# The experts' down-projection: high and low output weights side by side in one product of 512 columns

## The chip, the core and the metric

The kernel runs on one core of one Trainium2 chip. The metric is the device time of one execution in microseconds (us); the median of the runs shown is compared. The engines are TensorE (matrix products, in the profile PE, its loads of the stationary operand PEld), VectorE (DVE), ScalarE (ACT), GpSimd (POOL) and SyncE (SP, which issues DMAs).

## The reference

64 images, each 36 patches with a class token and 32 text tokens, make 64 x 69 = 4416 tokens of 256 channels. They pass an attention layer, a ternary feed-forward layer, a state-space layer, and at last a layer of 8 experts, each token going to its two best experts if these have room:

```python
x = inputs.reshape(G, S, Mm)
logits = jnp.einsum('GSM,ME->GSE', x, router_w)
...
dispatch, combine = _gating_top2(logits, C)
expert_inputs = jnp.einsum('GSEC,GSM->EGCM', dispatch, x)
layer_w0 = jnp.einsum('EGCM,EMH->EGCH', expert_inputs, w0_kernel)
layer_w1 = jnp.einsum('EGCM,EMH->EGCH', expert_inputs, w1_kernel)
hidden = jax.nn.gelu(layer_w0, approximate=True) * layer_w1
expert_outputs = jnp.einsum('EGCH,EHM->EGCM', hidden, wo_kernel)
out = jnp.einsum('EGCM,GSEC->GSM', expert_outputs, combine)
```

There are G = 8 groups, E = 8 experts and C = 140 slots per group and expert, so 1120 slots per expert; M = 256 channels and H = 1368 hidden units.

## The kernel before

Each engine has its own instruction stream, written out by hand, and the streams meet in counting semaphores. A float32 factor is split for TensorE into a high part (a ScalarE copy that rounds to the product's input type, fp32r) and a low part (a VectorE subtraction, what the rounding left). A product of two factors is three products into one PSUM accumulation: high x high, high x low, low x high.

The part of interest begins at about 634 us. Eight experts follow one another (a loop over e), each in three chunks j of 374, 374 and 372 slots; q = 3e + j counts the chunks. Within a chunk:

- **Up-projection.** The hidden units are cut into 11 row blocks (NH; ten of 128, the last of 88). For each block i, TensorE makes 12 products of 374 (372) columns, lines 514 to 516, into S or R in turn. ScalarE takes the gelu (gl, line 997), VectorE the product with the second half (hm, line 1329), ScalarE the high part (mhi, line 988) and VectorE the low part (mlo, line 1323). In chunk 0 both also split the output weights (wohi, line 1004, and wolo, line 1335), in chunk 2 the next expert's up weights (lines 923 and 1232).
- **Between.** TensorE transposes the next chunk's rows (line 764, into X); ScalarE and VectorE split them (gxhi, gxlo, line 1308), and VectorE copies each row's gate and token number (lines 1301 and 1302).
- **Down-projection.** The chunk's slots are cut into three tiles t of up to 125 slots (124 or 125). For each tile, TensorE runs over the 11 row blocks and makes three products a block, lines 801 to 803: stationary is mhi or mlo of the tile's slots, moving are the 256 columns of wohi or wolo. All 33 products of a tile accumulate into 256 columns of one bank of O; tiles 0 and 2 use the first bank, tile 1 the second. So tile 2 waits (semaphore y_sb) until tile 0's result was taken out.
- **Eviction.** ScalarE scales a tile's result by the gates into ys[t] (line 1018), having waited until the scatter of the chunk before out of ys[t] has landed. POOL then scatters ys[t] with an indirect DMA that adds to the output (line 1458).

What is queued around the change: on TensorE the next chunk's up-projection follows at once; on ScalarE the next chunk's first gl stands behind the third eviction; on VectorE the next chunk's first hm stands behind the copies of the metadata. The first product of block i + 2 waits until hm of block i was made, since it reuses its PSUM bank.

Of the kernel before, what the change touches and what calls it, by code (L numbers as in the profile page):

```python
# [21 lines left out]
F32 = mybir.dt.float32  # L22
F32R = mybir.dt.float32r
BF16 = mybir.dt.bfloat16
U32 = mybir.dt.uint32
ALU = mybir.AluOpType
ACT = mybir.ActivationFunctionType
AX = mybir.AxisListType.X

P = 128  # L30
# [4 lines left out]
D = 256  # L35
# [21 lines left out]
NH = len(HT)  # L57
# [4 lines left out]
ST = 3  # L62
# [11 lines left out]
def slot_tiles(n):  # L74

    a = -(-n // ST)
    return [(0, a), (a, a), (2 * a, n - 2 * a)]


SMAX = slot_tiles(NC)[0][1]  # L80


def fixed(c):
    return isinstance(c, int)


def fusion_kernel(nc, patches, txt, cls, pos0, pos, tok_b, w_patch, w_k, w_q, w_vT, w_p, b_k, b_q, b_v, b_p,
                  rot_cos, rot_sin, mask, w1T, b1, w2T, b2, b_wT, c_wT, log_a, d_param, w_r,
                  w0, w1, wo, ident, upper, tokno, slotbase, revno, out):
    ctx = ExitStack()  # L90
    with ctx:  # L91
# [3 lines left out]
        def sbuf(stack, name, shape, dt=F32):  # L95
            return stack.enter_context(nc.sbuf_tensor(name, shape, dt))
# [127 lines left out]
        assert 4 * 4 * KD * H <= 4 * NTILE * D, "w0 and w1, split before the rows are dispatched, fit in the place of h"  # L224
        whi = sbuf(ctx, "whi", [P, 2 * KD, H], F32R)
        wlo = sbuf(ctx, "wlo", [P, 2 * KD, H], F32R)
        wohi = sbuf(ctx, "wohi", [P, NH, D], F32R)
        wolo = sbuf(ctx, "wolo", [P, NH, D], F32R)
        gxhi = [sbuf(ctx, f"gxhi{j}", [P, KD, NC], F32R) for j in range(NJ)]
        gxlo = [sbuf(ctx, f"gxlo{j}", [P, KD, NC], F32R) for j in range(NJ)]  # L230
        gr = [sbuf(ctx, f"gr{j}", [SMAX, ST, ROW]) for j in range(NJ)]
# [3 lines left out]
        hm = [sbuf(ctx, f"hm{i}", [P, NC]) for i in range(2)]  # L235
        mhi = sbuf(ctx, "mhi", [P, NH, NC], F32R)
        mlo = sbuf(ctx, "mlo", [P, NH, NC], F32R)
        ys = [sbuf(ctx, f"ys{i}", [SMAX, D]) for i in range(ST)]


# [22 lines left out]
        h_out rbn_done rmv_done rve_done rrs_done rmn_done rnb_done rxn_done rows_done rxT_done rx_done  # L263
        lg_ps lg_taken tno_done rt rt_act rt_pe scattered0 scattered1 scattered2 xz_done
        w_load wo_load w_hi w_lo wo_hi wo_lo row0 row1 row2 gx_ps gx_hi gx_lo meta
        up_ps gl_done hm_done mhi_done mlo_done y_ps y_sb added0 added1 added2""".split()
        s = {n: sem(n) for n in names}
        scattered = [s["scattered0"], s["scattered1"], s["scattered2"]]
        added = [s["added0"], s["added1"], s["added2"]]
# [4 lines left out]
        def stand_alone(e):  # L274

            e.sem_inc(s["passed"], 1)
# [243 lines left out]
        def _(pe):  # L520
# [250 lines left out]

            def expert(e, last):
                for j, (_, n) in enumerate(CHUNKS):
                    q = e * NJ + j
                    pe.wait_ge(s["gx_lo"], q + 1)
                    for i, (h0, hn) in enumerate(HT):
                        if j == 0:
                            pe.wait_ge(s["w_lo"], e * NH + i + 1)

                        pe.wait_ge(s["hm_done"], q * NH + (NH + i - 1 if i else NH))  # L780
                        for w in range(2):
                            for k in range(KD):
                                ins = mm3(banks((S, R)[i % 2], n, hn)[:, w, :], whi[:, w * KD + k, h0:h0 + hn],
                                          wlo[:, w * KD + k, h0:h0 + hn], gxhi[j][:, k, 0:n], gxlo[j][:, k, 0:n],
                                          k == 0, k == KD - 1)
                        ins.then_inc(s["up_ps"], 1)
                    if j < NJ - 1:
                        gx_transpose(e, j + 1, False)
                    elif not last:
                        gx_transpose(e + 1, 0, False)  # L790
                    for t, (a0, a) in enumerate(slot_tiles(n)):

                        pe.wait_ge(s["y_sb"], q * ST + (ST, ST - 1, ST + 1)[t])
                        o = O[0:a, (t % 2) * 512:(t % 2) * 512 + D]
                        for i, (h0, hn) in enumerate(HT):
                            if t == 0:
                                pe.wait_ge(s["mlo_done"], q * NH + i + 2)
                                if j == 0:
                                    pe.wait_ge(s["wo_lo"], e * NH + i + 1)
                            lh, ll = mhi[0:hn, i, a0:a0 + a], mlo[0:hn, i, a0:a0 + a]  # L800
                            nc.tensor.matmul(o, lh, wohi[0:hn, i, :], start=i == 0, stop=False)  # L801
                            nc.tensor.matmul(o, lh, wolo[0:hn, i, :], start=False, stop=False)  # L802
                            ins = nc.tensor.matmul(o, ll, wohi[0:hn, i, :], start=False, stop=i == NH - 1)  # L803
                        ins.then_inc(s["y_ps"], 1)

            with pe.Fori(0, E - 1) as e:
# [5 lines left out]
        def _(act):  # L812
# [167 lines left out]

            def expert(e, last):
                for j, (_, n) in enumerate(CHUNKS):
                    q = e * NJ + j

                    def hidden_hi(i):
                        hn = HT[i][1]
                        act.wait_ge(s["hm_done"], q * NH + i + 1 + NH)
                        nc.scalar.activation(mhi[0:hn, i, 0:n], hm[i % 2][0:hn, 0:n], ACT.Copy).then_inc(s["mhi_done"], 1)  # L988

                    if j == 0:  # L990
                        act.wait_ge(s["wo_load"], e * 32 + 32)
                    if j == NJ - 1 and not last:
                        act.wait_ge(s["w_load"], e * 32 + 64)
                    for i, (h0, hn) in enumerate(HT):
                        act.wait_ge(s["up_ps"], q * NH + i + 1)
                        act.wait_ge(s["hm_done"], q * NH + i - 1 + NH)
                        nc.scalar.activation(gl[i % 2][0:hn, 0:n], banks((S, R)[i % 2], n, hn)[:, 0, :],  # L997
                                             ACT.Gelu_apprx_tanh).then_inc(s["gl_done"], 1)
                        if i == 0:
                            act.wait_ge(s["y_ps"], q * ST + 1)  # L1000
                        if i:
                            hidden_hi(i - 1)
                        if j == 0:
                            nc.scalar.activation(wohi[0:hn, i, :], wost[0:hn, i, :], ACT.Copy).then_inc(s["wo_hi"], 1)
                        if j == NJ - 1 and not last:
                            split_w(e + 1, i)
                    hidden_hi(NH - 1)
                    if not (last and j == NJ - 1):
                        nn = CHUNKS[(j + 1) % NJ][1]
                        act.wait_ge(s["gx_ps"], q + 2)  # L1010
                        nc.scalar.activation(gxhi[(j + 1) % NJ][:, :, 0:nn], banks(X, nn), ACT.Copy).then_inc(s["gx_hi"], 1)
                    for t, (a0, a) in enumerate(slot_tiles(n)):
                        act.wait_ge(s["y_ps"], q * ST + t + 2)
                        act.wait_ge(s["meta"], q + 1)

                        if not (fixed(q) and q == 0):
                            act.wait_ge(added[t], q * 16)
                        nc.scalar.activation(ys[t][0:a, :], O[0:a, (t % 2) * 512:(t % 2) * 512 + D], ACT.Copy,  # L1018
                                             scale=gate[j][0:a, t:t + 1]).then_inc(s["y_sb"], 1)

            expert(0, False)
            with act.Fori(1, E - 1) as e:
# [5 lines left out]
        def _(dve):  # L1028
# [287 lines left out]
            def expert(e, last):  # L1316
                for j, (_, n) in enumerate(CHUNKS):
                    q = e * NJ + j

                    def hidden_lo(i):  # L1320
                        hn = HT[i][1]
                        dve.wait_ge(s["mhi_done"], q * NH + i + 1)
                        nc.vector.tensor_tensor(mlo[0:hn, i, 0:n], hm[i % 2][0:hn, 0:n], mhi[0:hn, i, 0:n].bitcast(F32),  # L1323
                                                ALU.subtract).then_inc(s["mlo_done"], 1)

                    for i, (h0, hn) in enumerate(HT):
                        dve.wait_ge(s["mlo_done"], q * NH + max(i, 1))
                        dve.wait_ge(s["gl_done"], q * NH + i + 1)
                        nc.vector.tensor_tensor(hm[i % 2][0:hn, 0:n], gl[i % 2][0:hn, 0:n],  # L1329
                                                banks((S, R)[i % 2], n, hn)[:, 1, :], ALU.mult).then_inc(s["hm_done"], 1)  # L1330
                        if i:
                            hidden_lo(i - 1)
                        if j == 0:
                            dve.wait_ge(s["wo_hi"], e * NH + i + 1)
                            nc.vector.tensor_tensor(wolo[0:hn, i, :], wost[0:hn, i, :], wohi[0:hn, i, :].bitcast(F32),
                                                    ALU.subtract).then_inc(s["wo_lo"], 1)
                        if j == NJ - 1 and not last:
                            split_w(e + 1, i)
                    hidden_lo(NH - 1)
                    if j < NJ - 1:  # L1340
                        gx_split(j + 1, q + 1)
                        take_meta(e, j + 1)
                    elif not last:
                        gx_split(0, q + 1)
                        take_meta(e + 1, 0)

            expert(0, False)
            with dve.Fori(1, E - 1) as e:
# [171 lines left out]
```

## Time and profile before

| | |
|---|---|
| median of 3 runs | 1479.71 us (1478.43 to 1480.52) |
| the profiled execution | 1480.82 us |
| its span, first to last instruction | 1479.0 us |
| TensorE busy | 1344.5 us, 9638 products |
| VectorE busy | 797.8 us |
| ScalarE busy | 716.4 us |
| GpSimd busy | 465.4 us |
| mean granted clock of TensorE | 0.949 |

The profile is that of one execution. Busy time of an engine is the time in which at least one of its instructions ran; products on TensorE overlap, so the sum of their durations is more than that. The granted clock is given as a share of the full one.

### The profile page before, as it was taken

How to read it: one execution, taken by the hardware profiler on the slowest of the kernel's cores; microseconds unless marked ns; L12 is line 12 of the kernel's file. 1: busy time of each engine (PE TensorE's matmuls, PEld its weight loads, DVE VectorE, ACT ScalarE, POOL GpSimd, SP SyncE). 2: the span in 40 equal slices, each digit the busy share in tenths (PEclk: the TensorE clock that was granted, in tenths of full speed). 3: DMA queues.
4: the chain of work that ended last, by engine and by line, in shares of the span. 5: the costliest groups of instructions: out<-in, count | busy, mean ns of one | idle time of the engine just before them, and what ended most of it. 6: DMA issues, size and time to landing. Idle time of an engine off the chain costs nothing.

```text
span 1479.0 us, 28330 instructions
## 1 busy us (share of the span) xinstructions
PE 1344.5 (91%) x9638; PEld 1316.3 (89%) x9638; DVE 797.8 (54%) x2015; ACT 716.4 (48%) x1561; POOL 465.4 (31%) x526
## 2 busy tenths in 40 slices
PE   6889998999977766299999999999999999999997
PEld 6879998899976665299999999999999999999997
DVE  3478887577767865543543544544435435435432
ACT  3545555788857644343443444434435434434432
POOL 0156776111113677782121111111111112121211
PEclk9999999899999766599999999999999999999999
DMA  8940000200001122225142041030041130230000
GB/s 287 243 101 0 0 0 25 91 1 0 1 0 40 52 54 66 61 57 171 13 121 48 9 137 30 11 136 12 1 146 20 14 135 12 70 87 9 11 10 11
DMA packets 89092, 84.72 MB, mean 57 GB/s; under 512 B 39844, under 2 KB 80224, under 8 KB 88784
## 3 DMA queue, kind: packets, MB, share of 16 engines
q1 hardware_dynamic: 44496, 70.86, 15.1%
q0 software_dynamic: 44544, 13.22, 6.1%
q8 instruction: 26, 0.43, 0.1%
q14 instruction: 26, 0.21, 0.0%
HBM read 56.84 MB, written 32.56 MB: 60 GB/s over the span
## 4 chain that ended last, share of the span: by engine, by line
PE 57%; POOL 4%; issue 3%; DVE 1%; DMA 0%; POOLq 0%; ACT 0%; SPq 0%; DVEq 0%; ACTq 0%
PE S L514 7%; PE S L516 7%; PE S L515 7%; PE O L801 6%; PE O L802 6%; PE O L803 6%; PE R L516 6%; PE R L514 5%; PE R L515 5%; POOL xrows L1422 3%; PE X L764 1%; POOL rrstd L1437 1%; DMA gr<-xrows 0%; POOL rstd L452 0%; POOLq L91 0%
## 5 line engine op out<-in xcount | busy, mean ns | idle before, releaser
L1458 POOL DMA_INDIRECT out_h<-ys,tix x72 | 152.1, 2113 | 656.1 <-ACT ys L1018 403.2
L1329 DVE TENSOR_TENSOR hm<-gl,S 128x374 f32<-128x374 f32 (+1 forms) x144 | 78.3, 544 | 360.1 <-ACT gl L997 360.1
L801 PE MATMUL O<-wohi,mhi 128*124 128x256 f32 (+3 forms) x792 | 224.6, 284 | 0.0
L802 PE MATMUL O<-wolo,mhi 128*124 128x256 f32 (+3 forms) x792 | 222.4, 281 | 0.0
L803 PE MATMUL O<-wohi,mlo 128*124 128x256 f32 (+3 forms) x792 | 222.2, 281 | 0.0
L514 PE MATMUL S<-gxhi,whi 128*128 128x374 f32 (+3 forms) x576 | 192.7, 334 | 2.5 <-DVE gxlo L1308 2.0
L516 PE MATMUL S<-gxhi,wlo 128*128 128x374 f32 (+3 forms) x576 | 192.3, 334 | 0.0
L515 PE MATMUL S<-gxlo,whi 128*128 128x374 f32 (+3 forms) x576 | 192.0, 333 | 0.0
L516 PE MATMUL R<-gxhi,wlo 128*128 128x374 f32 (+1 forms) x480 | 159.9, 333 | 0.0
L514 PE MATMUL R<-gxhi,whi 128*128 128x374 f32 (+1 forms) x480 | 159.6, 333 | 0.0
L515 PE MATMUL R<-gxlo,whi 128*128 128x374 f32 (+1 forms) x480 | 159.5, 332 | 0.0
L802 PEld LDWEIGHTS O<-wolo,mhi 128*124 128x124 f32 (+3 forms) x792 | 146.9, 185 | 0.0
L803 PEld LDWEIGHTS O<-wohi,mlo 128*124 128x124 f32 (+3 forms) x792 | 146.8, 185 | 0.0
L801 PEld LDWEIGHTS O<-wohi,mhi 128*124 128x124 f32 (+3 forms) x792 | 146.7, 185 | 0.0
L1323 DVE TENSOR_TENSOR mlo<-hm,mhi 128x374 fp32r<-128x374 f32 (+3 forms) x264 | 142.8, 541 | 1.1
L997 ACT ACTIVATE gl<-S 128x374 f32<-128x374 f32 (+1 forms) x144 | 69.6, 484 | 145.6 <-PE S L516 145.6
L1018 ACT ACTIVATE ys<-O,gate 124x256 f32<-124x256 f32 (+1 forms) x72 | 34.2, 475 | 218.5 <-PE O L803 218.5
L988 ACT ACTIVATE mhi<-hm 128x374 fp32r<-128x374 f32 (+3 forms) x264 | 134.1, 508 | 2.0 <-DVE hm L1329 2.0
L1422 POOL DMA_INDIRECT xrows<-rows,slot x96 | 116.5, 1214 | 36.9 <-issue 30.1
L1329 DVE TENSOR_TENSOR hm<-gl,R 128x374 f32<-128x374 f32 (+1 forms) x120 | 65.3, 544 | 99.6 <-ACT gl L997 99.6
L997 ACT ACTIVATE gl<-R 128x374 f32<-128x374 f32 (+1 forms) x120 | 58.1, 484 | 117.3 <-PE R L516 117.3
L514 PEld LDWEIGHTS S<-gxhi,whi 128*128 128x128 f32 (+1 forms) x576 | 105.8, 184 | 4.3 <-issue 2.4
(231 smaller groups left out, 3329.9 us busy)
## 6 DMA issues: line engine op xcount, KB each, us to landing
wst<-in_w SPq DMA_DIRECT2D x16, 1368.0 KB, 8.9
wost<-in_wo SPq DMA_DIRECT2D x8, 1280.0 KB
xrows<-wst SPq DMA_DIRECT2D x1, 9275.0 KB, 43.8
pst<-in_patches SPq DMA_DIRECT2D x8, 864.0 KB, 4.7
out_h<-h SPq DMA_DIRECT2D x16, 276.0 KB
gr<-xrows SPq DMA_DIRECT2D x16, 258.8 KB
gr<-xrows SPq DMA_DIRECT2D x24, 128.4 KB
gr<-xrows SPq DMA_DIRECT2D x8, 256.7 KB
```

Source lines behind the costliest of these rows:

```text
L514: nc.tensor.matmul(o, ahi, xh, start=start, stop=False)
L515: nc.tensor.matmul(o, ahi, xl, start=False, stop=False)
L516: return nc.tensor.matmul(o, alo, xh, start=False, stop=stop)
L801: nc.tensor.matmul(o, lh, wohi[0:hn, i, :], start=i == 0, stop=False)
L802: nc.tensor.matmul(o, lh, wolo[0:hn, i, :], start=False, stop=False)
L803: ins = nc.tensor.matmul(o, ll, wohi[0:hn, i, :], start=False, stop=i == NH - 1)
L988: nc.scalar.activation(mhi[0:hn, i, 0:n], hm[i % 2][0:hn, 0:n], ACT.Copy).then_inc(s["mhi_done"], 1)
L997: nc.scalar.activation(gl[i % 2][0:hn, 0:n], banks((S, R)[i % 2], n, hn)[:, 0, :], ACT.Gelu_apprx_tanh).then_inc(s["gl_done"], 1)
L1323: nc.vector.tensor_tensor(mlo[0:hn, i, 0:n], hm[i % 2][0:hn, 0:n], mhi[0:hn, i, 0:n].bitcast(F32), ALU.subtract).then_inc(s["mlo_done"], 1)
L1329: nc.vector.tensor_tensor(hm[i % 2][0:hn, 0:n], gl[i % 2][0:hn, 0:n], banks((S, R)[i % 2], n, hn)[:, 1, :], ALU.mult).then_inc(s["hm_done" ...
L1422: pool.indirect_dma_start(out=xrows, out_offset=bass.IndirectOffsetOnAxis(slot[:, k, choice:choice + 1], 0), in_=rows[:, k, :], in_offset= ...
L1458: pool.indirect_dma_start(out=out, out_offset=bass.IndirectOffsetOnAxis(tix[j][0:a, t:t + 1], 0), in_=ys[t][0:a, :], in_offset=None, bound ...
```

## The change

The high and low output weights get one tensor, wo2, in which the 256 high columns of a row block stand ahead of its 256 low columns. The products mhi x wohi and mhi x wolo become one product of 512 columns over a whole bank of O: the first half gathers high x high, the second high x low. The third product, mlo x wohi, adds 256 columns to the first half as before. The two halves are added when they are taken out: ScalarE scales the second half by the gates into a new tile yt[t] (one per slot tile), and VectorE then multiplies the first half by the gates, adds yt[t] and writes ys[t]. The wait for the scatter out of ys[t] moves to VectorE, where the three new instructions of a chunk stand behind the copies of the metadata.

```diff
-        wohi = sbuf(ctx, "wohi", [P, NH, D], F32R)
-        wolo = sbuf(ctx, "wolo", [P, NH, D], F32R)
+        wo2 = sbuf(ctx, "wo2", [P, NH, 2, D], F32R)
...
+        yt = [sbuf(ctx, f"yt{i}", [SMAX, D]) for i in range(ST)]
...
@@ TensorE
-                        o = O[0:a, (t % 2) * 512:(t % 2) * 512 + D]
+                        o = O[0:a, (t % 2) * 512:(t % 2) * 512 + 2 * D]
...
-                            nc.tensor.matmul(o, lh, wohi[0:hn, i, :], start=i == 0, stop=False)
-                            nc.tensor.matmul(o, lh, wolo[0:hn, i, :], start=False, stop=False)
-                            ins = nc.tensor.matmul(o, ll, wohi[0:hn, i, :], start=False, stop=i == NH - 1)
+                            nc.tensor.matmul(o, lh, wo2[0:hn, i].rearrange("p c n -> p (c n)"), start=i == 0, stop=False)
+                            ins = nc.tensor.matmul(o[:, 0:D], ll, wo2[0:hn, i, 0, :], start=False, stop=i == NH - 1)
@@ ScalarE
-                            nc.scalar.activation(wohi[0:hn, i, :], wost[0:hn, i, :], ACT.Copy).then_inc(s["wo_hi"], 1)
+                            nc.scalar.activation(wo2[0:hn, i, 0, :], wost[0:hn, i, :], ACT.Copy).then_inc(s["wo_hi"], 1)
...
-                        if not (fixed(q) and q == 0):
-                            act.wait_ge(added[t], q * 16)
-                        nc.scalar.activation(ys[t][0:a, :], O[0:a, (t % 2) * 512:(t % 2) * 512 + D], ACT.Copy,
-                                             scale=gate[j][0:a, t:t + 1]).then_inc(s["y_sb"], 1)
+                        act.wait_ge(s["y_sb"], q * ST + t + 1)
+                        nc.scalar.activation(yt[t][0:a, :], O[0:a, (t % 2) * 512 + D:(t % 2) * 512 + 2 * D], ACT.Copy,
+                                             scale=gate[j][0:a, t:t + 1]).then_inc(s["y_low"], 1)
@@ VectorE
-                            nc.vector.tensor_tensor(wolo[0:hn, i, :], wost[0:hn, i, :], wohi[0:hn, i, :].bitcast(F32),
+                            nc.vector.tensor_tensor(wo2[0:hn, i, 1, :], wost[0:hn, i, :], wo2[0:hn, i, 0, :].bitcast(F32),
                                                     ALU.subtract).then_inc(s["wo_lo"], 1)
...
+                    for t, (a0, a) in enumerate(slot_tiles(n)):
+                        dve.wait_ge(s["y_low"], q * ST + t + 1)
+                        if not (fixed(q) and q == 0):
+                            dve.wait_ge(added[t], q * 16)
+                        stand_alone(dve)
+                        nc.vector.scalar_tensor_tensor(ys[t][0:a, :], O[0:a, (t % 2) * 512:(t % 2) * 512 + D],
+                                                       gate[j][0:a, t:t + 1], yt[t][0:a, :],
+                                                       ALU.mult, ALU.add).then_inc(s["y_sb"], 1)
```

## Rows read from the trace of the kernel before

**Rows 1.** The page: span, and busy time of each engine.
```profile
span 1479.0 us, 28330 instructions
PE 1344.5 (91%) x9638; PEld 1316.3 (89%) x9638; DVE 797.8 (54%) x2015; ACT 716.4 (48%) x1561; POOL 465.4 (31%) x526
```

**Rows 2.** Stretches of the expert part: busy us, granted clock, DMA share, GB/s.
```profile
800.00:1470.00 670.00, 670.00 (x4564) 665.80 (x4562) 292.82 (x640) 280.06 (x627) 124.73 (x59) 1.00 0.19 48
...
865.37:900.19 34.82, 34.82 (x239) 34.60 (x238) 12.56 (x28) 12.18 (x27) 6.22 (x3) 1.00 0.50 155
900.19:935.01 34.82, 34.82 (x239) 34.63 (x238) 18.27 (x37) 17.15 (x36) 6.17 (x3) 1.00 0.14 23
935.01:970.04 35.03, 35.03 (x239) 34.80 (x238) 16.12 (x39) 15.30 (x37) 6.62 (x3) 1.00 0.10 11
```

**Rows 3.** The chain of waits from 800 us to the end, by line.
```profile
by line: PE S L516 11.5%; PE S L514 11.5%; PE S L515 11.4%; PE O L801 11.4%; PE O L802 11.3%; PE O L803 11.3%; PE R L516 9.6%; PE R L514 9.5%; PE R L515 9.5%; PE X L764 1.7%; POOLq L91 0.3%; issue 0.1%; ACT ys L1018 0.1%; POOLq L1463 0.0%; 
```

**Rows 4.** Groups of instructions, line 801: busy us, mean ns.
```profile
L801 PE MATMUL O<-wohi,mhi 128*124 128x256 f32 (+3 forms) x792 | 224.6, 284 | 0.0
```

**Rows 5.** Timeline of TensorE, last group: start us, duration; first and last of 33.
```profile
1466.02 0.29 PE L801 MATMUL O<-wohi,mhi 128*124 128x256 f32 x1
...
1469.81 0.28 PE L803 MATMUL O<-wohi,mlo 88*124 88x256 f32 x1
```

**Rows 6.** Chain, one up-projection: first of 132 products, and what follows them.
```profile
912.57 0.17 PE S L514
...
935.01 0.54 PE X L764 x5
```

**Rows 7.** Timeline of TensorE: 23 products of attention, 24 of feed-forward, first and last.
```profile
149.97 0.28 PE L605 MATMUL S<-vlo,xhi 128*69 128x256 f32 x1
...
152.56 0.28 PE L606 MATMUL S<-vhi,xlo 128*69 128x256 f32 x1
...
400.09 0.28 PE L647 MATMUL R<-xhi,w1q 128*128 128x276 f32 x1
...
403.01 0.29 PE L634 MATMUL O<-hlo,w2q 128*128 128x276 f32 x1
```

**Rows 8.** Weight loads of lines 604 and 801: ns, least, median, most; mean.
```profile
L604 PEld LDWEIGHTS S<-vhi,xhi x25: 137/138/141, 120.1 to 152.2; 128*69 128x69 f32 x25
...
L801 PEld LDWEIGHTS O<-wohi,mhi 128*124 128x124 f32 x350 | 64.6, 185 | 0.0
```

**Rows 9.** Groups of VectorE: a scalar-tensor-tensor out of PSUM.
```profile
L1128 DVE SCALAR_TENSOR_TENSOR wm<-R,msk 69x276 f32<-69x276 f32 x16 | 6.8, 427 | 0.0
```

**Rows 10.** Timeline: handoff from ScalarE to VectorE.
```profile
970.08 0.48 ACT L997 ACTIVATE gl<-S 88x374 f32<-88x374 f32 x1 [0.87 <-PE S L516]
...
970.59 0.54 DVE L1329 TENSOR_TENSOR hm<-gl,S 88x374 f32<-88x374 f32 x1 [0.72 <-ACT gl L997]
```

**Rows 11.** Timeline: evictions and their neighbours in two chunks.
```profile
904.87 0.48 ACT L1018 ACTIVATE ys<-O,gate 125x256 f32<-125x256 f32 x1 [2.36 <-PE O L803]
...
908.50 0.28 PE L801 MATMUL O<-wohi,mhi 128*124 128x256 f32 x1
...
912.61 0.47 ACT L1018 ACTIVATE ys<-O,gate 124x256 f32<-124x256 f32 x1 [3.43 <-PE O L803]
...
915.32 0.54 DVE L1329 TENSOR_TENSOR hm<-gl,S 128x372 f32<-128x372 f32 x1 [11.58 <-ACT gl L997]
...
973.45 0.14 DVE L1302 COPY gate<-gr 124x1 f32 x1
...
974.77 0.47 ACT L1018 ACTIVATE ys<-O,gate 125x256 f32<-125x256 f32 x1 [2.41 <-PE O L803]
```

**Rows 12.** Waits from 800 us (us, times, longest), and the timeline's end.
```profile
ACT ys L1018 <- PE O L803: 182.1, 60, 3.4
...
1470.13 0.47 ACT L1018 ACTIVATE ys<-O,gate 124x256 f32<-124x256 f32 x1 [3.44 <-PE O L803]
1471.59 2.20 POOL L1458 DMA_INDIRECT out_h<-ys,tix  x1 [1.72 <-ACT ys L1018]
```

More of the change, by code:

```diff
@@ L265, in fusion_kernel @@
         w_load wo_load w_hi w_lo wo_hi wo_lo row0 row1 row2 gx_ps gx_hi gx_lo meta
-        up_ps gl_done hm_done mhi_done mlo_done y_ps y_sb added0 added1 added2""".split()
+        up_ps gl_done hm_done mhi_done mlo_done y_ps y_low y_sb added0 added1 added2""".split()
         s = {n: sem(n) for n in names}
```

## The prediction

> **What bounds the kernel now.** I read the page first. TensorE is busy 91% of a span of 1479.0 us, VectorE 54% and ScalarE 48% [rows 1]. The second view was the granted clock and the busy times of stretches inside the expert part: over 670 us TensorE is busy for all 670.00, at a granted clock of 1.00, the upper of its two levels (2.4 GHz), while VectorE and ScalarE are each busy for less than half [rows 2]. Three chunks in a row take 34.82, 34.82 and 35.03 us although their VectorE work goes from 12.56 to 18.27 us and their DMA share from 0.10 to 0.50 [rows 2]: what the other engines do does not move the period. Third, the chain of waits from 800 us on: it is TensorE's products and nothing else down to 0.3% [rows 3]; 34% of it are lines 801 to 803, the products this change rewrites. A microsecond of TensorE there is a microsecond of the result; one on VectorE or ScalarE is worth something only at the very end.
>
> The busy time of a product (284 ns on line 801 [rows 4]) is not its price: products overlap. The price is the distance from one start to the next, and I take it from long unbroken runs in the timeline. In the last group, 33 products of 256 columns start between 1466.02 and 1469.81: 32 distances in 3.79 us, **118.4 ns** [rows 5]. In the up-projection the chain shows 132 products of 372 columns between 912.57 and 935.01: **170.0 ns** [rows 6]. In the feed-forward layer 24 products of 276 columns start between 400.09 and 403.01: **127.0 ns** [rows 7].
>
> **The change part by part.** There are 792 triples (8 experts, 3 chunks, 3 slot tiles, 11 row blocks), one product of each of the three lines in each (line 801's row stands for the three [rows 4]). A triple costs 3 x 118.4 = 355.2 ns now. After the change it is one product of 512 columns and one of 256: the same 768 columns, one instruction and one load of the stationary rows fewer.
>
> *The removed load* saves nothing by itself. It takes 185 ns from start to end in the view of lines, but overlaps the products. The attention products move 256 columns with a load of 69 columns (138 ns instead of 185) [rows 8], and 23 of them start between 149.97 and 152.56, 117.7 ns apart [rows 7]. So 47 ns less of loading moves the price by 0.7 ns. Loads are hidden under products of 256 columns, and more so under 512.
>
> *The removed instruction* saves its fixed part, what a product costs besides its columns. No row shows 512 columns, so it must be extended. Between 256 and 372 columns the price grows by (170.0 - 118.4) / 116 = 0.445 ns a column, which leaves 118.4 - 256 x 0.445 = 4.5 ns fixed. This line gives 127.3 ns at 276 columns, where 127.0 was measured, so I take it: 512 columns cost 170.0 + 140 x 0.445 = 232.3 ns. The new triple costs 232.3 + 118.4 = 350.7, saving 4.5 ns; 792 x 4.5 = **3.6 us**. The bounds: with the price strictly proportional to columns as at 256 (0.4625 ns each) the long product costs 236.8 and nothing is saved; as at 372 (0.457) it costs 234.0, saving 2.2 us. With the flattest growth between two shapes, 0.43 from 256 to 276, it costs 228.5, and the triple saves 8.3 ns, in all 6.6 us.
>
> Here the rows show products of 256 columns 118.4 ns apart [rows 5]. The Trainium skill (TensorE: Matmul & The Clock Gate, Back-to-back issue gap) has one cycle a column and about 2.5 ns besides, 109 ns for 256 columns, which the measurement exceeds by 9 ns; it speaks against the change, since by it only 792 x 2.5 = 2.0 us (an estimate) are to be had. It is told beside rival B.
>
> *The eviction* was one ScalarE instruction of 0.48 us [rows 11]. Now ScalarE scales the low half into yt (the same 256 columns, so 0.48 us), then VectorE multiplies the high half by the gate and adds. The nearest row is a scalar-tensor-tensor out of PSUM of 276 columns, 427 ns [rows 9]. I take 0.42 us, and 0.03 for the handoff: gl ends at 970.56 and hm starts at 970.59 [rows 10]. 72 of them add 30 us to VectorE, which idles more than half of the expert part [rows 2].
>
> What can it delay? First, TensorE's third group of a chunk waits for the first group's eviction, as it reuses that half of O. The first eviction starts at 904.87, the third group at 908.50 [rows 11]: 3.63 us for 0.48 + 0.03 + 0.42 = 0.93, so 2.7 us spare. In the new kernel the group between is 11 x 350.7 = 3.86 us instead of 3.91, which takes off only 0.05. The VectorE instructions come in its queue behind the split of gx and the copies of the metadata. In the latest chunk that I saw, the last copy ends at 973.59, and ScalarE's eviction starts at 974.77 [rows 11]: VectorE is there first. Second, what queues behind the last of the three is the next chunk's first hm. It starts at 915.32 after 11.58 us of idleness; the new instruction would be done by 912.61 + 0.47 + 0.45 = 913.53 [rows 11]. Third, the wait on the scatter of the chunk before moves from ScalarE to VectorE; ScalarE never sat on it (all 60 waits ended with TensorE's product [rows 12]), so VectorE won't. POOL's scatters start half a microsecond later, in idle time. All of this is hidden and costs nothing, except at the end of the kernel.
>
> *The end.* After the last product come ScalarE's eviction (1470.13) and the last scatter (1471.59, 2.20 us) [rows 12]; VectorE's step comes between, in full: **+0.45 us, taken as 0.5**. The new tiles yt and the joined weight tensor add no instruction of their own.
>
> Sum: -3.6 + 0.5 = **-3.1 us**. The profiled execution took 1480.82 us, 1.8 us around its span of 1479.0, and would take 1477.7. It stands 1.1 us above the median of the runs, 1479.71; against that median the forecast is **1476.6 us**, 0.21% less.
>
> **The rivals.** *A: the long product is cheaper than the line says*, with the 0.43 ns a column found between 256 and 276 columns. Saved 6.6, net -6.1: 1473.6 us. Against it, from 276 to 372 the growth is 0.448, and the longer stretch weighs more.
>
> *B: there is almost no fixed part, and the change doesn't do what it says.* The price is proportional to the columns, which stay at 768 a triple: for it, 118.4, 127.0 and 170.0 ns are 0.4625, 0.460 and 0.457 ns a column, within 1.2%. Net between -1.7 and +0.5: 1478.0 to 1480.2 us. Beside it stands that rule of the Trainium skill (the same page and section), which by 2.0 us less 0.5 gives 1478.2, an estimate. The traces don't bear out its 109 ns, only a small fixed part.
>
> *C: the eviction in two engines becomes TensorE's wait*, the slower side. The place is the wait ahead of the third group. If VectorE reaches its first instruction late, TensorE idles by whatever exceeds the 2.7 us spare, 24 times. It turns the forecast into 0.2% slower from 0.25 us of idling a chunk (24 x 0.25 = 6.0 us): 1482.6 us. Against it, VectorE is ready over a microsecond early in the latest chunk, and the rows it waits for there had to land before TensorE's own transposes.
>
> *D: the product that fills a whole bank is dearer.* It makes the change a loss beyond 237.4 ns, and 0.2% slower from 241.2 ns (1482.7 us), which needs 0.51 ns for each of the last 140 columns. No pair of shapes shows over 0.47.
>
> **How the numbers follow.** Forecast 50% (net -2.0 to -4.5), A 15%, B 24%, C 5%, D 6%. The range reaches from A's 1473.6, less 1.6 for a still flatter growth and the scatter of the runs (1478.43 to 1480.52), to B's upper end with 0.6 of scatter: 1472.0 to 1480.8. About 0.2% (3 us) is what a measurement tells from no change. The forecast straddles it: 31 of its 50 points lie beyond, and with A's 15 faster has 46%; its rest and B, with a point of D, make 44% for no change; C and the most of D are slower, 10%.
>
> **What would show it.** The long product's distance: 11 pairs of a group of the down-projection in 3.86 us (now 33 products in 3.91), and a chunk's period of 34.67 instead of 34.82. In the chain TensorE still unbroken, with no wait ahead of line 801's successor. VectorE's new instruction near 0.42 us, idle until ScalarE's yt. The end 0.5 us longer after the last product. I am wrong if the pair takes 355 ns (B), if it takes under 347 (A), if TensorE shows idle time ahead of third groups (C), or if the pair takes over 359 (D).

## The result, and the profile after

Over 6 runs each the changed kernel took 1474.66 us (median; 1472.95 to 1478.17) and the kernel before 1479.49 (1478.43 to 1483.20): ratio 0.9967, 95% interval 0.9951 to 0.9982. The forecast was 1476.6 us in a range of 1472.0 to 1480.8. With 12 runs of it in the experiments below, beside 29 of the kernel before, the ratio was 0.9975 (0.9964 to 0.9986), 1476.66 against 1480.09 us.

The page of the profile after, its span and the busy times of the engines, against [rows 1]:

```profile
span 1472.8 us, 26950 instructions
PE 1338.1 (91%) x8846; PEld 1271.9 (86%) x8846; DVE 832.4 (57%) x2087; ACT 716.6 (49%) x1561; POOL 465.0 (32%) x526
...
L801 PE MATMUL O<-wo,mhi 128*124 128x512 f32 (+3 forms) x792 | 280.8, 397 | 0.0
L802 PE MATMUL O<-wo,mlo 128*124 128x256 f32 (+3 forms) x792 | 221.8, 280 | 0.0
L1349 DVE SCALAR_TENSOR_TENSOR ys<-O,gate,yt 124x256 f32<-124x256 f32 (+1 forms) x72 | 34.9, 484 | 201.3 <-ACT yt L1016 201.3
L1016 ACT ACTIVATE yt<-O,gate 124x256 f32<-124x256 f32 (+1 forms) x72 | 34.2, 475 | 214.9 <-PE O L802 214.9
```

TensorE has 792 products less and VectorE 72 instructions more. Stretches of the expert part after, in the columns of [rows 2]:

```profile
861.37:896.07 34.70, 34.70 (x205) 32.91 (x204) 14.03 (x32) 12.20 (x27) 6.22 (x3) 1.00 0.50 155
896.07:930.72 34.65, 34.65 (x206) 32.90 (x205) 19.57 (x40) 17.15 (x36) 6.17 (x3) 1.00 0.14 23
930.72:965.55 34.83, 34.83 (x206) 33.04 (x205) 17.73 (x42) 15.29 (x37) 6.61 (x3) 1.00 0.11 11
800.00:1463.00 663.00, 663.00 (x3894) 628.70 (x3893) 320.93 (x698) 279.55 (x626) 122.67 (x59) 1.00 0.19 48
```

TensorE is still busy for the whole of it at a granted clock of 1.00, and the three chunks of [rows 2], each from its first transpose to the next chunk's, take 34.70, 34.65 and 34.83 us instead of 34.82, 34.82 and 35.03. The chain of waits from 800 us on, by line, against [rows 3]: still products alone, with the two engines of the eviction in it only at the end.

```profile
by line: PE O L801 22.1%; PE S L516 11.6%; PE S L514 11.6%; PE S L515 11.5%; PE O L802 11.2%; PE R L516 9.7%; PE R L514 9.6%; PE R L515 9.5%; PE X L764 1.7%; POOLq L91 0.3%; issue 0.1%; DVE ys L1349 0.1%; ACT yt L1016 0.1%; POOLq L1469 0.0%
```

The clean measure is the down-projection of one chunk, from the start of its first product to the start of the next up-projection's first. In the timeline of TensorE after, the two ends of one:

```profile
896.63 0.47 PE L801 MATMUL O<-wo,mhi 128*125 128x512 f32 x1
...
908.28 0.34 PE L514 MATMUL S<-gxhi,whi 128*128 128x372 f32 x1
```

That is 11.65 us. The mean over the 22 chunks from 660 to 1440 us is 11.658, and 11.807 in the kernel before: 0.149 us a chunk, 4.5 ns for each of its 33 triples. The distances (means of some 700 each, good to about 0.2 ns) are 233.2 ns for the long product and 117.6 for the short, 350.8 a triple.

Worked out from the starts of the first and the last product of the expert part, this part shrank from 838.98 us (630.83 to 1469.81; it starts there, not at about 634) to 835.31 (627.70 to 1463.01), by 3.67 us. From the last product's start to the end of the span it grew from 9.20 to 9.83. The other 3.1 us of the 6.2 between the two spans lie ahead of the experts, where the change has nothing. The timeline's end, against [rows 5, 12]:

```profile
1463.01 0.28 PE L802 MATMUL O<-wo,mlo 88*124 88x256 f32 x1
1463.33 0.47 ACT L1016 ACTIVATE yt<-O,gate 124x256 f32<-124x256 f32 x1 [3.37 <-PE O L802]
1463.98 0.48 DVE L1349 SCALAR_TENSOR_TENSOR ys<-O,gate,yt 124x256 f32<-124x256 f32 x1 [3.36 <-ACT yt L1016]
1465.45 2.20 POOL L1464 DMA_INDIRECT out_h<-ys,tix  x1 [1.65 <-DVE ys L1349]
```

The last scatter starts 2.44 us after the last product instead of 1.78: VectorE's 0.48 us and 0.18 of handoff.

### The profile page after: what moved, and what is told of

It reads as the page before. It is cut to its first block, busy times and chain, and to the rows that moved or that the text cites. A ratio compares the mean times of both kernels' runs of the same rounds, so it can differ in the third digit from the quotient of the medians.

```text
span 1472.8 us, 26950 instructions
## 1 busy us (share of the span) xinstructions
PE 1338.1 (91%) x8846; PEld 1271.9 (86%) x8846; DVE 832.4 (57%) x2087; ACT 716.6 (49%) x1561; POOL 465.0 (32%) x526
## 4 chain that ended last, share of the span: by engine, by line
PE 57%; POOL 1%; DVE 1%; issue 1%; DMA 0%; ACT 0%; POOLq 0%; SPq 0%; DVEq 0%; ACTq 0%
PE O L801 13%; PE S L514 7%; PE S L516 7%; PE S L515 7%; PE O L802 6%; PE R L516 6%; PE R L514 6%; PE R L515 5%; PE X L764 1%; POOL xrows L1428 1%; DMA gr<-xrows 0%; POOL rrstd L1443 0%; POOLq L91 0%; DVE wlo L1230 0%; PE R L693 0%
## 5 line engine op out<-in xcount | busy, mean ns | idle before, releaser
L801 PE MATMUL O<-wo,mhi 128*124 128x512 f32 (+3 forms) x792 | 280.8, 397 | 0.0
L802 PE MATMUL O<-wo,mlo 128*124 128x256 f32 (+3 forms) x792 | 221.8, 280 | 0.0
L801 PEld LDWEIGHTS O<-wo,mhi 128*124 128x124 f32 (+3 forms) x792 | 146.3, 185 | 36.5
L1349 DVE SCALAR_TENSOR_TENSOR ys<-O,gate,yt 124x256 f32<-124x256 f32 (+1 forms) x72 | 34.9, 484 | 201.3 <-ACT yt L1016 201.3
L802 PEld LDWEIGHTS O<-wo,mlo 128*124 128x124 f32 (+3 forms) x792 | 147.0, 186 | 0.0
L1016 ACT ACTIVATE yt<-O,gate 124x256 f32<-124x256 f32 (+1 forms) x72 | 34.2, 475 | 214.9 <-PE O L802 214.9
L515 PEld LDWEIGHTS S<-gxlo,whi 128*128 128x128 f32 (+1 forms) x576 | 106.4, 185 | 1.4
```

Source lines behind the costliest of these rows:

```text
L515: nc.tensor.matmul(o, ahi, xl, start=False, stop=False)
L801: nc.tensor.matmul(o, lh, wo2[0:hn, i].rearrange("p c n -> p (c n)"), start=i == 0, stop=False)
L802: ins = nc.tensor.matmul(o[:, 0:D], ll, wo2[0:hn, i, 0, :], start=False, stop=i == NH - 1)
L1349: nc.vector.scalar_tensor_tensor(ys[t][0:a, :], O[0:a, (t % 2) * 512:(t % 2) * 512 + D], gate[j][0:a, t:t + 1], yt[t][0:a, :], ALU.mult, A ...
```

## The experiments

Four questions: is the gain TensorE's alone; does it belong to the removed instruction or to the removed load; is the long product's price on the line; and was the eviction hidden only by its spare time?

**The changed kernel again**, beside the next two:

> The changed kernel once more, beside the next two on the same chip. Theory 1 (the gain is TensorE's: a triple costs 350.8 ns instead of 355.3, 792 times, less 0.65 us at the end) gives -3.4 + 0.65 = -2.8 us, a ratio of 0.998. Theory 2 (the eviction or the start of the kernel gives part of the -4.8 us) gives a ratio near 0.9967 again. What the part ahead of the experts takes in this execution shows its scatter: 627.3 us before and 624.2 after were seen.

Ratio 0.9975 (0.9964 to 0.9986). The interval holds both theory 1's 0.998 and theory 2's 0.9967, so the trace has to decide. The expert part is 835.31 us, the same as in the first profile; its first product starts at 628.85 instead of 627.70.

**The product of 512 split in two of 256**, all else as changed:

```diff
-nc.tensor.matmul(o, lh, wo2[0:hn, i].rearrange("p c n -> p (c n)"), start=i == 0, stop=False)
+nc.tensor.matmul(o[:, 0:D], lh, wo2[0:hn, i, 0, :], start=i == 0, stop=False)
+nc.tensor.matmul(o[:, D:2 * D], lh, wo2[0:hn, i, 1, :], start=False, stop=False)
```

> The product of 512 columns is split into two of 256 with the same stationary rows; the two halves of the bank and the eviction by ScalarE and VectorE stay as in the changed kernel. Theory 1: distances of 118.4 ns for all three, 355.3 a triple, so 3.5 us slower than the changed kernel and 0.6 us slower than the kernel before (ratio 1.0004). Theory 2: the distances rise, but the time stays 1 us or more under the kernel before.

Ratio 0.9997 (0.9984 to 1.0010). In its timeline the same two ends of a down-projection:

```profile
900.22 0.36 PE L801 MATMUL O<-wo,mhi 128*125 128x256 f32 x1
...
912.04 0.33 PE L514 MATMUL S<-gxhi,whi 128*128 128x372 f32 x1
```

11.82 us, a mean of 11.810 over 22 chunks, and the expert part is 839.06 us: the kernel before, to 0.1 us. The two halves and the eviction in two engines are worth nothing to TensorE; the whole gain goes with the long product, that is, with one instruction and one load less. Theory 2 falls by the trace; the timing's interval alone does not exclude a part of it.

**The last slot tile in the old form**, for the end (ScalarE's part is shown; for this tile TensorE makes three products of 256 columns and VectorE does nothing):

```diff
+if last and j == NJ - 1 and t == ST - 1:
+    act.wait_ge(s["y_sb"], q * ST + ST + 2)
+    act.wait_ge(added[t], q * 16)
+    nc.scalar.activation(ys[t][0:a, :], O[0:a, 0:D], ACT.Copy,
+                         scale=gate[j][0:a, t:t + 1]).then_inc(s["y_sb"], 1)
+    continue
```

> The changed kernel, with the very last slot tile in the old form: three products of 256 into one half, ScalarE writes ys by itself. If the end costs what its two steps take, the time from the last product to the last instruction falls by 0.65 us to that of the kernel before, and the products of one tile cost 11 x 4.5 ns = 0.05 us; ratio 0.0004 under the changed kernel, which the timing can't tell. If the scatter's landing sets the end by something else, the end stays.

1476.67 us, ratio 0.9968 (0.9953 to 0.9982), not to be told from the changed kernel's by timing. Its timeline's end:

```profile
1469.06 0.28 PE L806 MATMUL O<-wo,mlo 88*124 88x256 f32 x1
1469.38 0.47 ACT L1022 ACTIVATE ys<-O,gate 124x256 f32<-124x256 f32 x1 [3.43 <-PE O L806]
1470.84 2.20 POOL L1476 DMA_INDIRECT out_h<-ys,tix  x1 [1.06 <-ACT ys L1022]
```

The scatter starts 1.78 us after the last product again, 0.66 less, and the expert part stays at 835.10 us. From the last product to the end of the span it is 9.31 us, against 9.83 and 9.97 in the two profiles of the changed kernel; the landing of the scatter varies by about a fifth of the step. By the trace this is the best of the kernels that compute the whole result.

**The product of 512 split into 384 and 128:**

```diff
-nc.tensor.matmul(o, lh, wo2[0:hn, i].rearrange("p c n -> p (c n)"), start=i == 0, stop=False)
+both = wo2[0:hn, i].rearrange("p c n -> p (c n)")
+nc.tensor.matmul(o[:, 0:384], lh, both[:, 0:384], start=i == 0, stop=False)
+nc.tensor.matmul(o[:, 384:512], lh, both[:, 384:512], start=False, stop=False)
```

> The product of 512 columns is split into one of 384 and one of 128 with the same stationary rows. If a product costs 4.5 ns and 0.445 ns a column whatever its load, the distances are 175.3, 61.5 and 118.4 ns, 355.2 in all, and the time is that of the kernel before plus 0.6 us. If a load of 125 columns needs about 107 ns of its own (the distance of the transposes), the product of 128 columns can't cover the next load and takes 107 or more: 46 ns x 792 = 36 us slower than the kernel before, some 1516 us.

1525.6 us, in one run. A triple in its timeline of TensorE, and the next one's first product:

```profile
1000.29 0.33 PE L802 MATMUL O<-wo,mhi 128*124 128x384 f32 x1
1000.47 0.22 PE L803 MATMUL O<-wo,mhi 128*124 128x128 f32 x1
1000.52 0.33 PE L804 MATMUL O<-wo,mlo 128*124 128x256 f32 x1
1000.69 0.34 PE L802 MATMUL O<-wo,mhi 128*124 128x384 f32 x1
```

The means are 176.0, 59.1 and 168.0 ns, 403 a triple: 384 columns cost about what the line gives (175.3), and 48 ns too much come up, after the product of 256 instead of after that of 128. The loads of the stationary rows tell why:

```profile
1000.47 0.18 PEld L804 LDWEIGHTS O<-wo,mlo 128*124 128x124 f32 x1
1000.57 0.19 PEld L802 LDWEIGHTS O<-wo,mhi 128*124 128x124 f32 x1
```

The load for the product of 256 starts with the product of 128, at 1000.47; the next load starts only at 1000.57, 0.05 us behind the product of 256 (1000.52), where the other loads start together with the product ahead of theirs. So the load of the product of 256 outlasts its cover, and the excess shows in that product's distance. The down-projection takes 13.38 us, 1.57 more than before; 24 of these are 37.7 us, about the 36 expected (the rest of the run's difference lies ahead of the experts, whose first product started at 636.96). The instructions and columns are as many as before, and only the cover differs: a load of 125 columns stays nearly out of sight under 256 columns and not under 128. So the load was near enough to the limit to ask for its share in the gain.

**Shorter loads.** Both kernels with the first 64, then the first 96 slots of each tile (one definition added, used by the products, the eviction and the scatter; 96 stands for 64 in the second pair):

```diff
+def short_tiles(n):
+    return [(a0, 64) for a0, a in slot_tiles(n)]
```

> The kernel before, with only the first 64 slots of each slot tile in the down-projection, the eviction and the scatter (the other slots' results are left out): loads of 64 columns instead of 124 or 125, products of 256 columns as before. Theory 1 (a fixed part of 4.5 ns in each instruction; loads are hidden): distance 117.7 to 118.4 ns. Theory 3 (a load of 125 columns under a product of 256 is a tight fit and costs about 1 ns a product; the instruction itself only 2 ns): 117.5 ns or less.

> The changed kernel, with only the first 64 slots of each slot tile (the other slots' results are left out). Theory 1: the pair still costs 4 ns or more less than three products of the same short loads. Theory 3: with short loads the pair costs only about 2 ns less (233.2 + 117.5 = 350.7 against 3 x 117.5 = 352.5), as the rest of the saved 4.4 ns was the loads' tight fit.

> The kernel before, with only the first 96 slots of each slot tile (the rest are left out). Distance 118.4 ns with loads of 125 columns, 117.4 with 64. If the load costs in proportion to its columns, 117.9; if it costs only once it hardly fits under the product, 117.4.

> The changed kernel, with only the first 96 slots of each slot tile (the rest are left out). The long product's distance was 233.2 ns with 125 slots and 231.0 with 64. If the slots (load columns or output partitions) cost in proportion, 232.1; if there is a step, one of the two. The pair saves 3.6 ns or more against b96 if the fixed part belongs to the instruction.

In the timeline of the kernel before with 64 slots, the two ends of a down-projection:

```profile
898.22 0.36 PE L806 MATMUL O<-wohi,mhi 128*64 128x256 f32 x1
...
909.90 0.33 PE L519 MATMUL S<-gxhi,whi 128*128 128x372 f32 x1
```

And in the changed kernel with 64 slots:

```profile
899.07 0.48 PE L806 MATMUL O<-wo,mhi 128*64 128x512 f32 x1
...
910.67 0.34 PE L519 MATMUL S<-gxhi,whi 128*128 128x372 f32 x1
```

The total times are of one run each (1477.33 before and 1477.05 changed with 64 slots, 1476.00 and 1476.92 with 96) and too near each other to tell anything. From the traces, means over 22 chunks and over some 700 distances:

| slots a tile | before: distance | before: down-projection | changed: long, short | changed: down-projection | saved a triple |
|---|---|---|---|---|---|
| 124 or 125 | 118.4 ns | 11.807 us | 233.2, 117.6 ns | 11.658 us | 4.5 ns |
| 96 | 117.6 ns | 11.715 us | 232.0, 117.5 ns | 11.610 us | 3.2 ns |
| 64 | 117.4 ns | 11.703 us | 231.4, 117.3 ns | 11.588 us | 3.5 ns |

With short tiles the pair still saves 3.2 to 3.5 ns. That is less than theory 1 asked for (4 ns with 64 slots, 3.6 with 96) and more than theory 3's 2, so neither holds as it stands: most of the gain is the instruction's fixed part, and about 1 ns of the 4.5 goes with the long tiles.

That this 1 ns is the loads' tight fit is likely and not shown. For it speaks that the product of 256 columns drops by 0.8 ns between 125 and 96 slots and by 0.2 from there to 64, more a step than a slope (117.6 with 96 slots, where 117.4 was expected for a step and 117.9 for a slope); and that with 125 slots the short product, whose load lies under a long one, costs 117.6, not 118.4. The long product's distance falls by 1.2 and 0.6 ns. Its own load lies under the short product of 256 columns, so it may hold the same tight fit, as the excess in the run with 384 and 128 columns showed in the distance of the product whose load it was. But the output's partitions are as many as the load's columns here, and shortening the one without the other was not tried.

**Another width**, 436 columns in every row block but a tile's first:

```diff
...
+nc.tensor.matmul(o[:, 0:436], lh, wo2[0:hn, i].rearrange("p c n -> p (c n)")[:, 0:436], start=False, stop=False)
```

> The changed kernel, with the long product cut to 436 columns in every row block but a tile's first (76 of the 256 low columns are left out there). On the line of 0.445 ns a column and 4.5 ns fixed the distance is 198.5 ns. On a line from 374 columns at 170.8 ns to 512 at 233.2 (0.452 a column) it is 198.8. If the price beyond 374 columns rises in steps or the full bank costs extra, it is below 197.

198.8 ns, by either line, which differ by 0.3 (198.5 and 198.8). The time, 1451.8 us in one run, is that of less work. The down-projection takes 10.63 us. The prices at 256, 276, 372, 436 and 512 columns, 118.4, 127.0, 170.0, 198.8 and 233.2 ns, stand on one line of 0.448 ns a column with 3.6 ns besides, within about half a nanosecond; within that the full bank costs nothing extra.

**The eviction's spare taken away:**

```diff
-dve.wait_ge(s["y_low"], q * ST + t + 1)
+dve.wait_ge(s["y_low"], q * ST + max(t + 1, 2))
```

> The changed kernel, but VectorE takes tile 0 out only once ScalarE has scaled tile 1. TensorE's third group waits for that. If TensorE alone sets the time and the spare of the third group is what kept the eviction hidden, TensorE idles ahead of each third group from the end of tile 1 through ScalarE's 0.48 us, the handoff of 0.2 us and VectorE's 0.48 us, about 1.4 us, 24 times: 34 us slower than the changed kernel, some 1508 us. If something else paces the chunks, less.

1515.3 us, in one run. Its waits, in us in total, times, longest:

```profile
PEld O L801 <- DVE ys L1349: 38.4, 24, 1.6
PE O L801 <- DVE ys L1349: 30.6, 24, 1.3
```

and one of the 24 in its timeline:

```profile
955.33 0.47 ACT L1016 ACTIVATE yt<-O,gate 124x256 f32<-124x256 f32 x1 [3.38 <-PE O L802]
956.05 0.88 DVE L1349 SCALAR_TENSOR_TENSOR ys<-O,gate,yt 124x256 f32<-124x256 f32 x2 [5.50 <-ACT yt L1016]
...
956.59 0.18 PEld L801 LDWEIGHTS O<-wo,mhi 128*124 128x124 f32 x1 [1.61 <-DVE ys L1349]
956.59 0.50 PE L801 MATMUL O<-wo,mhi 128*124 128x512 f32 x1 [1.29 <-DVE ys L1349]
```

The down-projection takes 13.20 us instead of 11.66, and the expert part 871.42 instead of 835.31: 36.1 us, 1.5 a chunk (the rest of the run's difference lies ahead of the experts, whose first product started at 632.26). The 36.1 us lie between the 30.6 and 38.4 us of the two rows: what TensorE idles there is in the result nearly one for one, at a granted clock that stays 1.00. So rival C was a real mechanism that the spare of the third group kept away.

## Why the prediction was right, and where a term was off

**What bounds it.** Right: TensorE's chain is unbroken, and 3.67 us off its products in the expert part came off that part.

**The removed instruction.** Predicted 4.5 ns a triple and 3.6 us; measured 4.5 ns and 24 x 0.149 = 3.6 us. The two prices in it were off and made up for each other, by luck: the long product costs 233.2 ns, not 232.3, the short one 117.6, not 118.4.

**The removed load.** This step was wrong in words: a load of 125 columns does not quite vanish under 256. The attention products, 0.7 ns cheaper with loads of 69 columns, had shown it, and I read them as proof that nothing was there. About 1 ns of the 4.5 goes with it, as far as the short tiles tell. It did no harm to the sum because the slope between 256 and 372 columns already held it, on its lower point.

**The eviction.** Hidden, as told. Between the first eviction of a chunk and its third group there was time: in the timeline after, yt starts at 900.76, ys ends at 901.96 and the third group starts at 904.42. These 2.46 us, and 2.33 to 2.54 over the 24 chunks, are a little less than the 2.7 of the prediction, as its eviction was taken too short. The moved wait cost nothing either; all 59 instructions of VectorE from 800 us on waited for ScalarE last:

```profile
DVE ys L1349 <- ACT yt L1016: 166.2, 59, 3.4
```

The end was mis-sized: 0.66 us in place of 0.5. The VectorE instruction took 0.484 us, not 0.42 (its neighbour row had one operand of another kind and 69 partitions), and the handoff 0.18 instead of 0.03. Here VectorE passes two waits and increments a semaphore before it starts; that these take it was not tried.

**The sum.** -3.6 + 0.7 = -2.9 us against a forecast of -3.1. The medians differ by 4.8 in the first comparison and by 3.4 in the second; 2.9 us would be a ratio of 0.9980, inside both intervals, and what goes beyond it was not traced to any part of the change. So the 4.8, outside the -2.0 to -4.5 that the prediction called its forecast and on the way to rival A, is no sign of A.

**The rivals.** A (228.5 ns for the long product) and D (a dearer full bank) are out by 233.2. D's bounds have a slip of sign: with 0.5 us lost at the end the change is a loss from 236.2 ns on, not 237.4, and 0.2% slower from 240.0, not 241.2; 233.2 is below them all. B came nearer than the sum shows: 233.2 lies halfway between the forecast's 232.3 and B's lower end of 234.0, and against B stands the pair, 350.8 ns where its prices make 352.4 to 355.2. Its proportional price gave 0.4625 to 0.457 ns a column; 512 columns cost 0.4555. C needed its spare taken away.

Beside B stood a rule. The Trainium skill (TensorE: Matmul & The Clock Gate, Back-to-back issue gap) has 518 cycles for 512 columns, 215.8 ns at the full clock (an estimate), with a fixed part of 2.5 ns, as the gap of an isolated product. The runs here show 233.2 ns and 3.6 on a line about 8% above it, and these decide.

## What to carry to other kernels

Where one engine is busy without a gap, a product's price is the distance between starts in a long run, and two or three widths in the same trace give its fixed part and its price per column; joining products of the same stationary rows then saves the fixed part and little else, here 1.3% of a triple in all. An extra step on an idle engine was free here as long as the buffer's spare exceeded it, which can be read from the timeline before, and it came back in full at the kernel's end. A change of a quarter of a per cent is seen more safely in the stretch it touches than in the whole time.

## What the runs showed that was not expected

The part ahead of the experts, the same code in all kernels here, ended between 627.70 and 636.96 us (the first product of the up-projection) in the twelve profiles of this study, a scatter larger than the change. A stretch of it, 450 to 540 us, before and in the kernel with 384 and 128 columns:

```profile
450.00:540.00 90.00, 64.46 (x473) 59.41 (x470) 69.05 (x283) 58.73 (x121) 52.51 (x92) 0.80 0.17 47
```

```profile
450.00:540.00 90.00, 65.56 (x448) 61.42 (x449) 66.78 (x267) 58.89 (x120) 47.99 (x86) 0.74 0.16 44
```

There TensorE is not busy all the time and the granted clock is between its two levels on average, 0.80 in the one and 0.74 in the other, with fewer products done in the latter. This goes with the later start (630.83 and 636.96 us). Over the twelve traces the time at the lower level ahead of the experts runs from 139 us (start at 627.70) to 164 (636.96) and rises with the start, at a correlation of 0.96; that it is the cause was not tried.
